# A token and attention pipeline with its tensor-engine order changed, and k and v taken from a 64-row latent in two row strips

## The diff under test

q of a tile is a product of its own, 256 wide. The latent `h @ Wdown` is computed transposed, twice over, so that rows 0 to 63 and rows 64 to 127 of a 128 x 128 tile hold the same 64 values of each token; ScalarE copies it out of PSUM, and k and v are two 64-deep products 256 wide, one in each half of the rows, into two banks. The folding products and their two scaled copies are gone. In TensorE's step the q, k, v products stand ahead of the second scores instead of behind them. The first piece of the experts moves ahead of `a_S` and `a_T`. The first attention's output goes into b4 instead of b1, and the first scores no longer wait for its addition (`a_done`). At the start the small inputs are loaded ahead of the first attention's weights, `cst` is loaded last, and VectorE does its weight softmax after its first pipeline step.

```diff
@@ loads
-        load(wqT, rows(dr["L0_attn_wqT"], KD), "w0_in")
-        load(wkT, rows(dr["L0_attn_wkT"], KD), "w0_in")
-        load(w_vs, rows(dr["L0_attn_wvT"], KD), "w0_in")
         load(typ_i[:], dr["typesT"], "small_in")
...
         load(ident[:], dr["ident"], "small_in")
-        load(cst[:], dr["cst"], "small_in")
-        load(w_qkv[:, :, 0:D], rows(dr["L0_ffn_Wq"], KD), "wf_in")
-        load(w_dT, dr["L0_ffn_WdownT"], "wf_in")
-        load(w_up, dr["L0_ffn_Wup"], "wf_in")
+        load(wqT, rows(dr["L0_attn_wqT"], KD), "w0_in")
+        load(wkT, rows(dr["L0_attn_wkT"], KD), "w0_in")
+        load(w_vs, rows(dr["L0_attn_wvT"], KD), "w0_in")
+        load(w_q, rows(dr["L0_ffn_Wq"], KD), "wf_in")
+        for n in range(2):
+            load(w_d[:, :, n * LAT:(n + 1) * LAT], rows(dr["L0_ffn_Wdown"], KD), "wf_in")
+            load(w_up[n * LAT:(n + 1) * LAT, :], dr["L0_ffn_Wup"], "wf_in")
...
+        load(cst[:], dr["cst"], "w1_in")
@@ TensorE, step_ab
                 transpose(b7[:, D:2 * D], x3[w % 2], KD, "c_T")
+            if t is not None:
+                if t == 0:
+                    pe.wait_ge(s["wf_s"], 4)
+                    pe.wait_ge(s["kv_dn"], 2)
+                pe.wait_ge(s["b_xT"], t + 1)
+                pe.wait_ge(s["a_done"], min(t + 3, B))
+                if due(t - 1):
+                    pe.wait_ge(s["b_OT"], t - 1)
+                    pe.wait_ge(s["b_x3"], t - 1)
+                product(b5[:, D:D + P], kt(w_d), kt(xT[t % 2]), "b_dn")
+                product(b4[:, 0:D], kt(xT[t % 2]), kt(w_q), None)
+                pe.wait_ge(s["b_dnS"], t + 1)
+                for n, half in enumerate((b4[:, D:2 * D], b5[:, 0:D])):
+                    rows_ = slice(n * LAT, (n + 1) * LAT)
+                    ins = pe.matmul(half, dnT[rows_, :], w_up[rows_, n * D:(n + 1) * D], start=True, stop=True)
+                ins.then_inc(s["b_qkv"], 1)
             if u is not None:
                 pe.wait_ge(s["b_aug"], 64 * (u + 1))
...
                 ins.then_inc(s["b_S2"], 1)
-            if t is not None:
...
-                product(b4, kt(xT[t % 2]), kt(w_qkv, 0, 2 * D), None)
-                product(b5[:, 0:D], kt(xT[t % 2]), kt(w_qkv, 2 * D, 3 * D), "b_qkv")
             if w is not None:
...
                 product(b7[:, D:D + E], kt(eT[w % 2]), kt(w_g), "c_lg")
+            if w is not None:
+                experts(0)
             if (q is not None or z is not None) and due(2 * i):
                 pe.wait_ge(s["b_exp"], 2 * i)
...
                 transpose(b2, xn[z % 2], KD, "a_T")
-            if w is not None:
-                experts(0)
...
-                pe.matmul(b1[:, 0:D], ET[q % 2], vn, start=True, stop=True).then_inc(s["a_O"], 1)
+                if u is not None:
+                    pe.wait_ge(s["b_OT"], u + 1)
+                pe.matmul(b4[:, 0:D], ET[q % 2], vn, start=True, stop=True).then_inc(s["a_O"], 1)
...
                 if q is not None:
                     pe.wait_ge(s["a_E"], q + 1)
-                    pe.wait_ge(s["a_done"], q + 1)
...
-                for c in range(KD):
-                    pe.matmul(PS[:, 4 + 2 * c, :], w_dT[:, c * P:(c + 1) * P], w_up, start=True, stop=True
-                              ).then_inc(s["kv_ps"], 1)
-                pe.matmul(b5, dn_b, w_up, start=True, stop=True).then_inc(s["kv_ps"], 1)
+                pe.matmul(b1, dn_b, w_up[0:LAT, :], start=True, stop=True).then_inc(s["fold_ps"], 1)
@@ ScalarE, step_ab
+            if t is not None:
+                act.wait_ge(s["b_dn"], t + 1)
+                if due(t):
+                    act.wait_ge(s["b_qkv"], t)
+                copy(dnT, b5[:, D:D + P], "b_dnS")
             if u is not None:
                 exponentials(0)
                 exponentials(1)
@@ VectorE
-        (weight softmax and ident_b ahead of everything)
...
-        for i in range(-6, B):
+        step_ab(-6)
+        (weight softmax and ident_b)
+        for i in range(-5, B):
             step_ab(i)
```

More of the change, by code:

```diff
@@ L42 @@
     "pads_in small_in ids_in w0_in wf_in w1_in rows0 rows1 rows2 rows3 experts_in "
-    "p_set masks ident_b prep wa_ps wa wv_mx wv_ex wv_ri wv_s wf_s "
+    "p_set masks ident_b prep fold_ps wa wv_mx wv_ex wv_ri wv_s wf_s "
     "n_ep n0_st n0_ag n0_rs n1_st n1_ag n1_rs n2_ag n2_rs "
@@ L50 @@
     "a_x a_xt a_ng a_h a_xn a_T a_xT a_u a_v a_uT a_vs a_S a_mx a_E a_ri a_vn a_hv a_O a_done "
-    "kv_ps kv_dn pads_c "
+    "kv_dn pads_c b_dn b_dnS "
     "b_x2 b_xb b_rq b_T b_xT b_qkv b_pad b_QT b_S b_nm b_nT b_nTs b_aug b_VT b_V b_S2 b_exp b_PV b_OT b_ri "
@@ L159, in program @@
     b_qkv = carve(2, (3 * D,))
-    w_qkv = carve(2, (KD, 3 * D))
+    w_q = carve(2, (KD, D))
+    w_d = carve(2, (KD, P))
+    dnT = carve(2, (P,))
     wqT = carve(2, (KD, D))
@@ L165, in program @@
     w_vs = carve(2, (KD, D))
-    w_dT = carve(2, (D,), LAT)
     dn_b = carve(2, (P,), LAT)
-    w_up = carve(2, (2 * D,), LAT)
+    w_up = carve(2, (2 * D,))
     w_o0 = carve(2, (KD, D))
@@ L612, in _ @@
         for c in range(KD):
-            product(PS[:, c, 0:D], kt(wqT, c * P, (c + 1) * P), kt(wkT), "wa_ps")
+            product(PS[:, c, 0:D], kt(wqT, c * P, (c + 1) * P), kt(wkT), "fold_ps")
         def masked(bank, mask):
@@ L745, in step_ab @@
             if i == -2:
-                pe.wait_ge(s["wf_in"], 16 * 20)
+                pe.wait_ge(s["wf_in"], 16 * 22)
                 pe.wait_ge(s["kv_dn"], 1)
-                for c in range(KD):
-                    pe.matmul(PS[:, 4 + 2 * c, :], w_dT[:, c * P:(c + 1) * P], w_up, start=True, stop=True
-                              ).then_inc(s["kv_ps"], 1)
-                pe.matmul(b5, dn_b, w_up, start=True, stop=True).then_inc(s["kv_ps"], 1)
-        pe.wait_ge(s["small_in"], 16 * 8)
+                pe.matmul(b1, dn_b, w_up[0:LAT, :], start=True, stop=True).then_inc(s["fold_ps"], 1)
+        pe.wait_ge(s["small_in"], 16 * 7)
         pe.wait_ge(s["wa"], 2)
@@ L864, in _ @@
         pe.wait_ge(s["ident_b"], 1)
-        pe.wait_ge(s["w1_in"], 16 * 7)
+        pe.wait_ge(s["w1_in"], 16 * 8)
         xn_T(0)
@@ L957, in _ @@
         for c in range(KD):
-            act.wait_ge(s["wa_ps"], c + 1)
+            act.wait_ge(s["fold_ps"], c + 1)
             copy(w_a[:, c, :], PS[:, c, 0:D], "wa")
@@ L1050, in step_ab @@
                                ).then_inc(s["n2_ag"], 1)
-            if i in (-2, -1, 0, 1):
-                act.wait_ge(s["wf_in"], 16 * 20)
+            if i in (-2, 0, 1):
+                act.wait_ge(s["wf_in"], 16 * 22)
             if i == -2:
                 for k in range(KD):
[L1055 to L1059, removed]
+                    copy(w_q[:, k, :], w_q[:, k, :], "wf_s", scale=col[:, k:k + 1])
+                    copy(w_d[:, k, :], w_d[:, k, :], "wf_s", scale=col[:, k:k + 1])
             if i == 0:
@@ L1164, in stats @@
             count = ready(dve, NORMS[x][1] + t + 1)
-            dve.wait_ge(s["small_in"], 16 * 8)
+            dve.wait_ge(s["small_in"], 16 * 7)
             dve.wait_ge(s[f"n{n}_st"], count)
@@ L1301, in step_ab @@
                 dve.wait_ge(s["a_hv"], q + 1)
-                dve.tensor_tensor(h[:, q, :], b1[:, 0:D], h[:, q, :], ALU.add).then_inc(s["a_done"], 1)
+                dve.tensor_tensor(h[:, q, :], b4[:, 0:D], h[:, q, :], ALU.add).then_inc(s["a_done"], 1)
             if i == -3:
-                dve.wait_ge(s["wf_in"], 16 * 20)
+                dve.wait_ge(s["wf_in"], 16 * 22)
                 dve.tensor_copy(dn_b, col[0:LAT, 4:5].to_broadcast([LAT, P])).then_inc(s["kv_dn"], 1)
             if i == -1:
-                dve.wait_ge(s["wf_in"], 16 * 20)
-                dve.wait_ge(s["kv_ps"], 3)
-                dve.tensor_tensor(b_qkv[:, D:3 * D], b5, b_up, ALU.add).then_inc(s["kv_dn"], 1)
+                dve.wait_ge(s["wf_in"], 16 * 22)
+                dve.wait_ge(s["fold_ps"], 3)
+                dve.tensor_tensor(b_qkv[:, D:3 * D], b1, b_up, ALU.add).then_inc(s["kv_dn"], 1)
             if t is not None:
@@ L1407, in step_d @@
                 dve.tensor_copy(kT[q % 2][:].rearrange("p g t -> p (g t)"), b7).then_inc(s["h_kTs"], 1)
-        for i in range(-6, B):
+        step_ab(-6)
+        dve.wait_ge(s["w0_in"], 48)
+        for k in range(KD):
+            dve.tensor_reduce(wv_small[:, k:k + 1], w_vs[:, k, :], AX.X, ALU.max, negate=True).then_inc(s["wv_mx"], 1)
+        for k in range(KD):
+            dve.wait_ge(s["wv_ex"], k + 1)
+            dve.reciprocal(wv_small[:, 4 + k:5 + k], wv_small[:, 2 + k:3 + k]).then_inc(s["wv_ri"], 1)
+            dve.wait_ge(s["wv_ri"], k + 1)
+            dve.tensor_scalar(w_vs[:, k, :], w_vs[:, k, :], wv_small[:, 4 + k:5 + k], 1.0 / D, ALU.mult, ALU.mult
+                              ).then_inc(s["wv_s"], 1)
+        dve.tensor_copy(ident_b[:], ident[:]).then_inc(s["ident_b"], 1)
+        for i in range(-5, B):
             step_ab(i)
@@ L1437, in _ @@
         dve.wait_ge(s["e_lgs"], B)
+        dve.wait_ge(s["w1_in"], 16 * 8)
```

(2 more changed lines are left out.)

## What the kernel has to compute

```python
h = h + _L0_attn_ref(_layernorm(h, axis=-1), L0_attn_wk, L0_attn_wq, L0_attn_wv)
h = h + _L0_ffn_ref(_layernorm(h, axis=-1), ...)

def _L0_ffn_ref(x, ...):                               # H = 16, HD = 16, D = 256, L = 64, E = 8
    h = _rmsnorm(x, gamma1)
    q = (h @ Wq + bq).reshape(b, t, H, HD)
    kv = ((h @ Wdown + bdown) @ Wup + bup).reshape(b, t, H, 2 * HD)
    k, v = jnp.split(kv, 2, axis=-1)
    att = jnp.einsum('bthd,btgd->bthg', q, k) / np.sqrt(HD).astype(np.float32)
    att = jax.nn.softmax(att, axis=-1)
    out = jnp.einsum('bthg,btgd->bthd', att, v).reshape(b, t, D)
    x = x + (out @ Wo + bo)
    h2 = _rmsnorm(x, gamma2)
    gate = jax.nn.softmax(h2 @ Wg + bg, axis=-1)
    return x + jnp.einsum('btd,edf,bte->btf', h2, We, gate)
```

## The kernel as it stood

| | |
|---|---|
| median of 3 runs | 824.03 us (821.83 to 825.77) |
| profiled execution | 823.94 us, span 822.2 us, mean granted TensorE clock 0.941 of full speed |
| PE (TensorE matmul) busy | 699.2 us, 85% of the span |
| PEld (its weight loads) | 479.1 us, 58% |
| DVE (VectorE) | 419.5 us, 51% |
| POOL (GpSimd) | 349.3 us, 42% |
| ACT (ScalarE) | 268.3 us, 33% |
| chain that ended last | PE 66%, DVE 7%, POOL 6%, DMA 6%, ACT 5% |

### Its profile

One profiled execution on the slowest core, in us unless ns is written; L12 is line 12 of the kernel. 1 busy time (PEld: TensorE's weight loads), 2 busy tenths in 40 slices (PEclk: granted clock), 3 DMA queues, 4 the chain that ended last, 5 costly groups with the idle time before them and its releaser, 6 DMA issues.

```text
span 822.2 us, 16243 instructions
## 1 busy us (share of the span) xinstructions
PE 699.2 (85%) x5790; PEld 479.1 (58%) x5791; DVE 419.5 (51%) x910; ACT 268.3 (33%) x557; POOL 349.3 (42%) x593
## 2 busy tenths in 40 slices
PE   1766899999999999997789999988419999999993
PEld 1544556555665655553467777767306777777772
DVE  3755577777776566553567777663331222222221
ACT  1223444444433333342155565554101111111110
POOL 4873355555554443323444444442012444444441
PEclk9987799999999999999999999995559999999997
DMA  7400000000000000000592000000380111111110
GB/s 206 149 14 8 8 8 8 9 2 2 2 2 2 2 1 3 2 2 0 186 298 86 28 27 28 27 28 14 116 239 26 47 41 50 37 51 46 41 36 11
DMA packets 27508, 38.86 MB, mean 47 GB/s; under 512 B 5102, under 2 KB 20655, under 8 KB 27441
## 3 DMA queue, kind: packets, MB, share of 16 engines
q1 hardware_dynamic: 23360, 27.73, 11.2%
q0 software_dynamic: 4080, 10.23, 4.4%
HBM read 31.52 MB, written 7.21 MB: 47 GB/s over the span
## 4 chain that ended last, share of the span: by engine, by line
PE 66%; DVE 7%; POOL 6%; DMA 6%; ACT 5%; SPq 5%; issue 4%; DVEq 0%; POOLq 0%; ACTq 0%
PE PS L603 25%; PE PS L898 14%; PE PS L913 7%; PE PS L774 5%; POOL W L526 4%; DMA W<-W 3%; PE PS L597 3%; SPq L372 3%; PE PS L642 3%; PE PS L722 2%; PE PS L795 2%; ACT W L1087 2%; SPq L324 2%; PE PS L929 2%; ACT W L950 2%
## 5 line engine op out<-in xcount | busy, mean ns | idle before, releaser
L603 PE MATMUL PS<-W 128*128 128x256 f32 (+3 forms) x968 | 307.0, 459 | 19.7 <-ACT W L950 7.5
L603 PEld LDWEIGHTS PS<-W 128*128 128x128 f32 x968 | 162.4, 198 | 104.9 <-issue 70.7
L950 ACT ACTIVATE W<-PS 128x256 f32<-128x256 f32 (+2 forms) x210 | 81.1, 408 | 207.4 <-PE PS L597 95.0
L898 PE MATMUL PS<-W,late 128*128 x368 | 118.2, 465 | 1.8 <-DVE late L1517 1.8
L898 PEld LDWEIGHTS PS<-W,late 128*128 128x128 f32 x368 | 68.9, 193 | 33.8 <-issue 3.8
L597 PE MATMUL PS<-ident,W 128*128 128x128 f32 x288 | 50.8, 292 | 20.7 <-DVE W L1175 18.0
L433 POOL TENSOR_TENSOR rs<-rs,neghalf 128x1 f32<-128x1 f32 x96 | 57.0, 594 | 8.0
L597 PEld LDWEIGHTS PS<-ident,W 128*128 128x128 f32 x288 | 35.1, 147 | 41.2 <-issue 25.7
L556 POOL DMA_INDIRECT out<-v_all,si x23 | 23.2, 1008 | 81.5 <-DVE v_all L1494 81.5
L520 POOL TENSOR_TENSOR pad<-W 128x256 f32<-128x256 f32 x32 | 22.7, 730 | 68.3 <-DVE W L1392 68.3
L1205 DVE SCALAR_TENSOR_TENSOR W<-PS,W 128x256 f32<-128x256 f32 x64 | 30.8, 482 | 39.4 <-PE PS L603 38.2
(11 more groups left out here) (164 smaller groups left out, 1069.2 us busy)
## 6 DMA issues: line engine op xcount, KB each, us to landing
W<-in_gateT SPq DMA_DIRECT2D x8, 704.0 KB, 12.1
W<-in_upT SPq DMA_DIRECT2D x8, 704.0 KB, 11.3
W<-in_downT SPq DMA_DIRECT2D x8, 448.0 KB, 13.2
W<-in_L_ffn_We SPq DMA_DIRECT2D x8, 256.0 KB
W<-in_downT SPq DMA_DIRECT2D x8, 256.0 KB, 11.7
xn_rows<-W SPq DMA_DIRECT2D x16, 128.0 KB, 1.7
h_rows<-h SPq DMA_DIRECT2D x16, 128.0 KB, 1.8
W<-W SPq DMA_DIRECT2D x64, 2.0 KB
```

What stands on the lines that cost most here:

```text
L603: ins = pe.matmul(dst, a, b, start=n == 0, stop=n == len(lhsT) - 1)
L898: ins = pe.matmul(PS[:, 1 + 2 * half + n, 0:IH], xsT[u][:, k, :], w, start=k == 0, stop=k == KD - 1)
L950: act.activation(dst, src, ACT.Copy, **k).then_inc(s[sem], 1)
```

## On the chip

Change in run time: -4.1%.

The changed kernel takes 792.45 us (median of 4 runs, 786.95 to 792.97), the kernel before beside it 824.9 us (median of 4). The ratio is 0.9586, 95% interval 0.9541 to 0.9631: 4.1% faster, 32 us. The prediction was 791 us, in a range of 782 to 804 us.

The account below looks back on a forecast made before the run. The prediction took TensorE to bound the kernel where the change acts; 24 us from 11 full steps, 7 us from 5 late steps and 2 us at the start made about 33 us, giving 791 us, range 782 to 804 us.

Parts of the forecast that it names:

- TensorE bounds the pipeline, with short waits: Where the change acts, TensorE sets the pace: in a steady step of about 20.8 us it idles only 1.39 and 0.4 us.
- the late steps: Late pipeline steps, DMA wait 0.91 us: about 1.5 us less a step over 5 steps, 7 us.
- The DMA wait: Ahead of the second scores: the q, k, v products fill TensorE's 1.39 us wait for the small DMAs, 1.4 us a step.
- The product: q, k, v in the new form take 0.4 to 0.9 us less than the old product's 2.6 us, taken as 0.8.
- ScalarE's copy of the latent: Between the latent and the k and v products: the copy hides behind the q product.
- The exponentials: Behind the second scores: experts(0) takes 1.7 us, the exponentials 1.94 us, so 0.3 us of new wait stays.
- The dropped wait on the addition: Ahead of the first scores: TensorE's 0.4 us wait for VectorE's addition goes, 0.4 us a step.
- The start: At launch: earlier small loads and the lost folding give 2 us, part of it lost to the later attention weights.
- the first eleven steps: Pipeline steps with everything in flight: some 2.2 us less a step, over 11 steps 24 us.
- the later stages: The two stages behind the pipeline keep their time.
- a clock a tenth lower over the pipeline: Strongest way to slower: denser stream lowers the granted clock a tenth over 350 us, ending near 829 us; slower 0.04.

## Looking back

### Why the prediction was right, and where its terms were off

The main cause of the 32 us is the order of TensorE's instructions. With q, k and v again from one folded product but everything else as in the changed kernel, the launch took 796.0 us, beside 825.8 us of the kernel before. With the same folded product moved back behind the second scores it took 815.6 us. The place of that one product is thus worth 19.6 us, its shorter form 3.5 us between the medians (792.5 against 796.0), a difference that their intervals leave open. The place is worth that only because other work took over what the product had covered: with the first piece of the experts moved back behind the first attention's scores, and all else as in the changed kernel, the launch took 816.4 us.

**TensorE bounds the pipeline, with short waits.** This was the ground of the prediction, and it held. It said 0.8 us a step for less work, 1.4 us for a DMA wait that is filled, 0.4 us for a wait that is dropped, less 0.3 us for a new wait; these add up to 2.3 us and not to its 2.2. What came: a steady step went from 20.30 to 18.31 us, late ones from 17.25 to 15.83 us. The step was forecast 2.2 us shorter and came 2.0 us shorter, 1.5 us in the late steps and 1.4 us there. Taken back one behind the other, the parts of the 2.0 us are 0.58 us for the shorter product, 1.00 us for its place ahead of the second scores, and 0.42 us for the rest (the early piece of the experts, the dropped wait and the other bank together, which no run separates). Taken back alone from the changed kernel, the early piece of the experts costs 1.63 us a step and the dropped wait 1.34 us. With the 0.58 and the 1.00 us that is 4.6 us, more than twice the whole gain: the parts depend on each other, and their shares hold only for the order in which they are taken back.

**The DMA wait.** The prediction took 1.4 us for it, from the one step of the kernel before in which it was longest, 1.39 us; that step took 20.82 us and its neighbours 20.30 us. In the other steady steps the wait is 0.90 us. It did vanish: in the new order the latent, q, k and v take 2.04 us there, and the second scores start with no idle time. This term was mis-sized by 0.5 us, since a row of one step was taken for all of them.

**The product.** The forecast was 0.8 us less, within 0.4 to 0.9: some 2.6 us for the old product, 1.30 us for the latent and q, and 0.43 us for k and v if the two strips overlap. The folded product takes 2.68 us up to the next instruction at the new place, the new form 2.04 us: 0.64 us less, 0.58 us by the step. Of the 2.04 us, 1.40 us are the latent and q. The two 64-row strips do overlap: 0.64 us for the pair, and 1.06 us with both in one strip. So the overlap came, but the pair is 0.21 us longer than forecast. The Trainium skill, "TensorE: Matmul & The Clock Gate", section "The mechanism", has tiles in different row groups of the array overlap. These two times agree. ScalarE's copy of the latent stayed hidden behind q in the steady and late steps, as forecast; in the first two steps TensorE waited 1.63 and 0.49 us for it.

**The exponentials.** The prediction put the first piece of the experts against the 1.94 us of the exponentials and left 0.3 us of new wait. None of it shows as a wait of TensorE's matmuls in a steady step. With that piece moved away, TensorE stood 1.5 us for the exponentials in each step; the piece holds TensorE for 1.8 us and so covers them. The forecast left out the experts' small gate product, 8 wide, which also stands there and covers about 0.5 us of the 1.94 us. Without the piece the launch took 816.4 us, the step 19.94 us at full clock. The gain of the new order is there only if other work covers the exponentials.

**The dropped wait on the addition.** The prediction took the 0.4 us that it cost before. With this wait put back into the new order TensorE stood 1.27 us at it, the step took 1.34 us more and the launch 801.7 us. The timelines show why. VectorE works without a gap from the first attention's scores to this addition, about 6.3 us. In the kernel before, TensorE had 7.7 us of other work between those scores and the first scores of the latent block, and VectorE itself stood 0.36 us for it ahead of the addition. With the experts' piece moved ahead of the first attention's scores TensorE has 6.0 us left there, arrives sooner, and VectorE is the one that is late. Taken away together with the move the wait was worth more than its row before shows.

**The start.** The prediction gave the earlier small loads and the lost folding 2 us. The first scores came 4.2 us earlier, but neither is the main reason: with the old start put back they came only 1.2 us later, and the launch took 790.4 us, no longer than the changed kernel; with the folding put back they came 1.2 us earlier still. The reason given for this term failed. What the timelines show in its place is the dropped wait on the addition: in the kernel before TensorE stood 2.61 us ahead of the first scores of tile 0, and with the old start but without this wait it did not stand there. How much of it stays is open: with only this wait put back TensorE stood 1.72 us there and still reached these scores at 55.2 us, as some of the records ahead of them ran at the full clock in that launch and at the half clock in the changed kernel's (2.02 against 3.71 us for the same twelve).

**The first two steps and the granted clock.** The prediction priced the first eleven steps alike, kept the later stages unchanged and named a clock a tenth lower over the pipeline as the way to a slower kernel. That lower clock did not come: from 104 us before and from 92 us after up to 340 us every step had 1.00. The mean fell from 0.941 to 0.932, and the differences lie mainly at the two ends of the pipeline.

The first two steps gained 7.9 us where two steady ones gain 4.0. In the kernel before they took 22.2 us each, with a clock of 0.70 and 0.77 and with waits of 3.16 and 2.35 us for the DMAs and 1.95 us for the addition; after the change 18.3 us each, with a clock of 0.81 and 0.91 and none of these waits, but with waits for ScalarE of 1.63 and 0.49 us (the latent's copy) and 2.06 us (the exponentials, with no tile for the experts yet). Of the 3.9 us beyond two steady steps, 2.9 us are matmuls that take less time and 1.0 us is less waiting, by TensorE's busy times (32.8 against 28.5 us in these two steps, 18.96 against 18.24 us in a steady one). This belongs for the most part to the order and is not luck: with the folded product moved from ahead of the second scores to behind them and nothing else, these two steps grew from 36.7 to 42.9 us, by 6.3 us where two steady steps grow by 2.0 us, and DMA waits of 3.15 and 2.67 us came back. Its size is rough, as launches with the same order differ there (36.5 us in the changed kernel, 37.7 us with the old start).

Behind the pipeline 3.0 us were lost again: after the change TensorE stood 1.75 us for VectorE at 343.95 us and then had half clock for some time, in which the same records took about twice as long. First the rows of the kernel before, then those of the changed kernel, both from the timelines:

```profile
380.79 1.13 PE L603 MATMUL PS<-W 128*128 128x256 f32 x4 [0.52 <-ACT W L950]
...
382.73 1.88 PE L603 MATMUL PS<-W 128*128 128x512 f32 x4
```

```profile
344.88 2.08 PE L605 MATMUL PS<-W 128*128 128x256 f32 x4 [0.52 <-ACT W L956]
...
347.98 3.62 PE L605 MATMUL PS<-W 128*128 128x512 f32 x4
```

The busy times by stretch give 0.62 for the clock of the changed kernel there:

```profile
343.00:352.00 9.00, 6.84 (x14) 3.33 (x14) 1.74 (x6) 1.24 (x4) 1.54 (x3) 0.62 0.01 2
```

The same gap of 1.73 us is there in the kernel before and left the clock at 1.00. With the old start the changed kernel also kept 1.00 there, and reached the causal scores 38.8 us after the second scores of tile 15, not 41.8. The other traces fall in line: this stretch took 40.2 to 40.6 us in the five with a clock of 0.96 over it, 38.8 us in the two with 1.00, 41.8 us in the one with 0.92. So the 3.0 us are clock and belong to no instruction of the change. Why one launch gets the low clock there and another doesn't was not tried.

Added up from the two traces, the eleven steps gave 26.5 us where 24 were forecast, the late steps 5.2 us where 7 were, the start 4.2 us where 2 were, and 4.0 us were lost behind the pipeline where nothing was forecast. These misses nearly cancel. That the total lies within 1.5 us of the forecast is in part luck. The main mechanism was right, the reason given for the start was not, and the sizes of several terms were off.

### What to carry to other kernels

When an engine that is busy nearly all the time waits in each step for a long chain of others (here maxima, transpose, copy and four small DMAs), put independent work of the same engine between the start of the chain and the wait, and look for what that work covered where it stood: here it hid the exponentials, and without other work in its old place most of the gain was lost again (816.4 us against 792.5 us). Read a wait from all its steps and not from one, the first steps too, where it was up to 3.16 us here and 0.90 us later. A wait that is small in the old order has to be priced in the new one, where the waiting engine arrives earlier.

### What the runs showed of the hardware

- TensorE, two products of 64 rows, 256 columns, float32: 0.64 us up to the next instruction in two row strips, their matmuls starting in pairs 0.007 us apart; 1.06 us in one strip, 0.22 to 0.32 us apart.
- The granted clock fell behind a wait of 1.5 us in some steps and not in others, with the same work around it: in the run with the experts' piece moved back, one step of 19.94 us had 1.00, and the next, of 22.91 us, 0.84. Behind a wait of 1.51 us four records 512 wide took 3.62 us, behind one of 1.52 us 1.88 us. Of eleven waits of 1.51 or 1.52 us between 85 and 295 us some were followed by the half clock and some not. In a step where it fell, such a wait cost another 1.5 to 3.0 us beside its own length (steps of 21.5 to 22.9 us against 19.94 us). The Trainium skill, "TensorE: Matmul & The Clock Gate", section "What's actually happening", has the clock gated to half by how busy TensorE was just before. The low level behind the waits agrees, and the steps that kept the full clock show that a wait of this length alone doesn't decide it.
- The stretch from the second scores of tile 15 to the first causal scores, with the same work in eight traces, took 38.8 us at a granted clock of 1.00, 40.2 to 40.6 us at 0.96 and 41.8 us at 0.92.
- Identical steps repeat to 0.06 us at full clock, but for an odd one that is 0.1 to 0.5 us longer (20.82 us among steps of 20.30 us), so the usual step length from one profile resolves differences (0.37 us, 2% of a step) that the medians of whole launches, with runs up to 9 us apart, do not.
